# One core, a four-layer graph network: gate products in split float32r, longer staging loads, a new step order

**Profile.** How to read it: one execution, slowest core, us unless ns; L and a number is a source line. 1 busy time by engine, 2 the same in 40 slices (tenths; PEclk the granted TensorE clock), 3 DMA queues, 4 the chain that set the end, 5 groups by cost and what they waited for, 6 DMA issues and landing times.

```text
span 1372.4 us, 17822 instructions
## 1 busy us (share of the span) xinstructions
PE 1181.4 (86%) x5840; PEld 656.6 (48%) x5840; DVE 1012.6 (74%) x2441; ACT 805.1 (59%) x1553; POOL 301.8 (22%) x342
## 2 busy tenths in 40 slices
PE   2446899898989999898989999898989999898876
PEld 2223364555545464545545453645545453644343
DVE  1337587988979696988879696988879696976741
ACT  2225558484756657584856667584857667572522
POOL 4202031311404031311304031312303031300101
PEclk9667799999999999999999999999999999998989
DMA  4050604224060605123050606033060606041100
GB/s 119 1 107 1 139 1 73 75 43 97 10 138 9 139 9 95 52 52 88 22 127 9 139 9 121 26 57 83 31 117 9 138 9 131 9 64 37 39 8 8
DMA packets 82477, 83.76 MB, mean 61 GB/s; under 512 B 8144, under 2 KB 66000, under 8 KB 82384
## 3 DMA queue, kind: packets, MB, share of 16 engines
q1 hardware_dynamic: 82384, 82.61, 28.3%
HBM read 65.42 MB, written 16.78 MB: 60 GB/s over the span
## 4 chain that ended last, share of the span: by engine, by line
PE 47%; DVE 35%; ACT 8%; issue 5%; DMA 2%; POOL 2%; SPq 1%; POOLq 0%; DVEq 0%; ACTq 0%
DVE maxes L599 13%; PE p_out L1018 7%; PE p_exp L1005 6%; PE p_max L997 4%; PE p_conv L1188 3%; PE p_out L1188 3%; ACT pr L832 3%; PE p_f L1094 3%; PE p_out L1181 3%; DVE f_stat L582 2%; PE p_f L1086 2%; DVE pr L623 2%; PE p_conv L1156 2%; PE p_conv L1157 2%; PE p_conv L1158 2%
## 5 line engine op out<-in xcount | busy, mean ns | idle before, releaser
L599 DVE TENSOR_REDUCE maxes<-p_max 128x1 f32<-128x512 f32 x512 | 326.0, 680 | 127.1 <-PE p_max L997 126.4
L623 DVE SCALAR_TENSOR_TENSOR pr<-adj_T,pr 128x1024 f32<-128x1024 f32 x256 | 302.6, 1218 | 20.3 <-ACT pr L832 20.2
L832 ACT ACTIVATE pr<-p_exp 128x512 f32<-128x512 f32 x512 | 277.6, 596 | 60.7 <-PE p_exp L1005 57.5
L997 PE MATMUL p_max<-k_st,q_st 96*128 96x512 bf16 x512 | 175.0, 398 | 51.6 <-DVE maxes L599 30.6
L1005 PE MATMUL p_exp<-q_st,k_st 99*128 99x512 bf16 x512 | 167.8, 386 | 17.6 <-ACT pr L832 14.8
L1018 PE MATMUL p_out<-pr,vals 128*32 128x512 f32 x1024 | 137.6, 613 | 3.0 <-ACT o_T L848 3.0
L1156 PE MATMUL p_conv<-conv_h,w_conv2h 128*128 128x512 f32 x272 | 131.9, 485 | 3.4 <-DVE conv_l L740 3.4
L997 PEld LDWEIGHTS p_max<-k_st,q_st 96*128 96x128 bf16 x512 | 49.0, 99 | 139.3 <-DVE maxes L599 93.9
L506 POOL TENSOR_SCALAR t_var<-t_mom 128x4 f32<-128x4 f32 x16 | 3.7, 230 | 491.3 <-DVE t_mom L586 491.3
L1005 PEld LDWEIGHTS p_exp<-q_st,k_st 99*128 99x128 bf16 x512 | 45.9, 98 | 134.2 <-ACT pr L832 101.6
L1157 PE MATMUL p_conv<-conv_h,w_conv2l 128*128 128x512 f32 x272 | 108.4, 399 | 0.0
(11 more groups left out here) (178 smaller groups left out, 2000.2 us busy)
## 6 DMA issues: line engine op xcount, KB each, us to landing
adj_T<-adj_t SPq DMA_DIRECT2D x16, 1024.0 KB, 8.0
mask_T<-adj_t SPq DMA_DIRECT2D x16, 1024.0 KB, 10.5
q_st<-q_dram SPq DMA_DIRECT2D x96, 128.0 KB, 4.8
k_st<-k_dram SPq DMA_DIRECT2D x96, 128.0 KB, 8.0
q_dram<-q_part SPq DMA_DIRECT2D x16, 384.0 KB, 2.6
k_dram<-k_part SPq DMA_DIRECT2D x16, 384.0 KB, 3.1
x_in<-x SPq DMA_DIRECT2D x16, 256.0 KB, 9.2
out<-x SPq DMA_DIRECT2D x16, 256.0 KB, 2.4
```

Of the source, the lines that this page charges most:

```text
L599: dve.tensor_reduce(maxes[:, h, 2 * half + b:2 * half + b + 1], p_max[:, b, :], AX.X, ALU.max).then_inc(s_mx, 1)
L623: dve.scalar_tensor_tensor(out=pr[:, r, :, :], in0=adj_T[:, att.par, t, :].unsqueeze(1).to_broadcast([P, 2, N]), scalar=ADJ_EPS, in1=pr[:, ...
L832: act.activation(pr[:, k % RING, b, :], p_exp[:, b, :], ACT.Exp).then_inc(s_e, 1)
L997: pe.matmul(p_max[:, b, :], q_st[0:SCORE_ROWS, att.par, h, qb * P:qb * P + P], k_st[0:SCORE_ROWS, att.par, h, :], start=True, stop=True).t ...
```

**Timings so far.**

| what | value |
|---|---|
| time, median of 3 runs | 1371.98 us (1367.77 to 1372.86) |
| the profiled execution's own time | 1374.17 us |
| its span in the trace | 1372.4 us |
| TensorE busy (PE) | 1181.4 us, 86% |
| VectorE busy (DVE) | 1012.6 us, 74% |
| ScalarE busy (ACT) | 805.1 us, 59% |
| GpSimd busy (POOL) | 301.8 us, 22% |
| mean granted TensorE clock | 0.953 of full speed |
| chain that ended last, by engine | PE 47%, DVE 35%, ACT 8%, issue 5%, DMA 2%, POOL 2% |

**Computes.**

```python
h = relu(layernorm(x));  x = x + gcn(h, adj)
h = relu(layernorm(x));  x = x + laplacian_layer(h, adj)
h = relu(layernorm(x));  x = x + attention_8_heads(h, adj)
h = relu(layernorm(x));  x = x + layer3(h, adj)

def layer3(x, mask):
    x_conv = relu(bn2(conv17(relu(bn1(conv1(x))))) + x)
    s = x @ w_se.T + b_se                       # 3 columns
    A = exp(-squared_distance(s, s)) * mask
    x_nmp = A @ relu(x @ w_msg.T + b_msg)
    gi = concat([x_conv, x_nmp]) @ w_ih.T + b_ih
    gh = x @ w_hh.T + b_hh
    r = sigmoid(gi_r + gh_r);  z = sigmoid(gi_z + gh_z)
    n = tanh(gi_n + r * gh_n)
    return (1 - z) * n + z * x
```

**Modification.** The gates' weights are split once into float32r high and low parts, and so are their three inputs: ScalarE writes the high parts, GpSimd subtracts to get the low parts. Each of the nine float32 products becomes three float32r ones (high x high, low weight x high, high weight x low). The float32 weights are loaded into the ring of probabilities, the messages take the place of their embedding, and two more tiles share memory with others. The parts of q and k are reordered so that the six stacked copies come from three loads each in place of six, from a DRAM layout with one long run per row; each part is written as soon as it is ready. All slots and steps are renumbered.

```diff
-Q_PARTS = [0, 0, 1, 0, 2, 1]
-K_PARTS = [0, 1, 0, 2, 0, 1]
+Q_PARTS = [0, 0, 0, 1, 1, 2]
+K_PARTS = [0, 1, 2, 0, 1, 0]
+
+RUNS = [(0, 3), (3, 2), (5, 1)]
 SPLITS = len(Q_PARTS)
...
-    stats0=86, rstd0=89, shift0=94, relu0=92, turn0=0, hT0=1, seq=6, seqcopy=28, gcn=22, neg=31, x1=23,
-    degpow=58, degrs=47, stats1=24, rstd1=10, shift1=31, relu1=39, stats2=38, rstd2=19, scale2=38, turn2=44,
-    xnT=50, uv=45, vcopy=57, uscale=58, softin=57, soft=69, x2=63, x2b=73, stats3=72, rstd3=86, shift3=74,
-    relu3=74, turn3=73, hT3=75, qk=75, v=87, vcopy3=89, turnM0=39, splitM0=44, turnM1=63, splitM1=73,
-    outcopy0=88, outcopy1=99, outT=2, norm=2, turnY=10, yT=23, proj=14, x3=11, stats4=16, rstd4=0, shift4=18,
-    relu4=30, turn4=32, hT4=31, conv1=34, conv1relu=32, convsplit=27, emb=34, msg=39, parts=43, turnE=39,
-    copyE=44, nmpT=69, xconv=98, xrelu=88, grur=100, gater=110, gruz=97, gatez=105, gruh=103, gateh=122,
-    grun=105, nin=103, nact=123, new=107, back=120, x4=118,
+    tsplit=44, tlow=18, nmplow=114, xlow=114, stats0=75, rstd0=89, shift0=87, relu0=95, turn0=0, hT0=16, seq=17,
+    seqcopy=29, gcn=17, neg=32, x1=17, degpow=18, degrs=44, stats1=20, rstd1=15, shift1=23, relu1=51, stats2=28,
+    rstd2=16, scale2=16, turn2=43, xnT=53, uv=45, vcopy=54, uscale=55, softin=57, soft=70, x2=65, x2b=70,
+    stats3=70, rstd3=79, shift3=71, relu3=72, turn3=74, hT3=74, qk=75, v=92, vcopy3=89, turnM0=40, splitM0=31,
+    turnM1=68, splitM1=71, outcopy0=82, outcopy1=99, outT=1, norm=0, turnY=6, yT=22, proj=18, x3=4, stats4=5,
+    rstd4=14, shift4=11, relu4=31, turn4=32, hT4=44, conv1=35, conv1relu=47, convsplit=21, emb=27, msg=52,
+    parts=28, turnE=40, copyE=51, nmpT=70, xconv=97, xrelu=87, grur=100, gater=120, gruz=98, gatez=95, gruh=102,
+    gateh=121, grun=103, nin=102, nact=123, new=103, back=127, x4=111,
 )
 
 STEPS = dict(
-    max=(2, 3, 4, 7, 17, 28, 31, 35, 40, 44, 45, 46, 48, 51, 55, 60),
-    take=(1, 2, 3, 7, 18, 19, 25, 34, 45, 47, 48, 51, 53, 55, 57, 58),
-    scores=(47, 50, 54, 56, 59, 64, 69, 73, 74, 76, 82, 87, 88, 91, 99, 99),
-    exp=(59, 60, 60, 63, 64, 70, 70, 75, 76, 77, 84, 88, 88, 95, 99, 99),
-    probs=(53, 55, 61, 61, 75, 76, 79, 81, 83, 90, 99, 99, 99, 99, 99, 99),
-    use=(67, 67, 73, 73, 79, 81, 85, 85, 94, 96, 99, 99, 99, 99, 99, 99),
-    qpart=(76, 77, 78),
-    kpart=(76, 80, 87),
-    qrest=(77, 83),
-    krest=(82, 86),
-    agg=(16, 20, 21, 29),
-    lap=(49, 52, 54, 58),
-    colsum=(16, 28, 29, 30),
-    conv2=(35, 37, 37, 38, 38, 38, 39, 41, 44, 46, 65, 66, 71, 72, 73, 83, 89),
+    max=(0, 1, 2, 8, 20, 29, 33, 36, 41, 43, 44, 46, 47, 49, 53, 58),
+    take=(0, 0, 1, 3, 8, 13, 21, 25, 39, 39, 45, 52, 53, 53, 57, 63),
+    scores=(46, 49, 53, 55, 56, 61, 72, 74, 75, 76, 81, 84, 87, 93, 97, 98),
+    exp=(61, 64, 68, 68, 70, 71, 72, 74, 76, 78, 79, 83, 87, 87, 88, 91),
+    probs=(53, 53, 61, 63, 72, 74, 80, 81, 82, 83, 89, 96, 98, 98, 99, 99),
+    use=(69, 71, 72, 73, 78, 78, 83, 83, 95, 96, 96, 96, 97, 97, 99, 99),
+    qpart=(76, 78, 83),
+    kpart=(76, 79, 84),
+    qrest=(76, 85),
+    krest=(82, 85),
+    agg=(21, 23, 28, 32),
+    lap=(48, 51, 54, 55),
+    colsum=(24, 25, 26, 29),
+    conv2=(36, 39, 39, 40, 40, 40, 40, 40, 41, 43, 63, 64, 67, 73, 74, 85, 89),
     dist=(42, 44),
-    near=(44, 50),
-    mask=(63, 63, 64, 65),
-    nmp=(61, 61, 61, 63),
+    near=(52, 53),
+    mask=(23, 57, 61, 63),
+    nmp=(57, 58, 59, 60),
...
-        w_gru = sb("w_gru", [P, 3, 3 * D])
+        w_gruh = sb("w_gruh", [P, 3, 3 * D], F32R)
+        w_grul = sb("w_grul", [P, 3, 3 * D], F32R)
...
-        v_lap = sb("v_lap", [P, NT, D])
+        v_lap = gcn_pre
...
+        t_high = sb("t_high", [P, N], F32R)
+        t_low = sb("t_low", [P, N], F32R)
...
-        nmp_T = sb("nmp_T", [P, N])
+        nmp_high = sb("nmp_high", [P, N], F32R)
+        nmp_low = sb("nmp_low", [P, N], F32R)
         y_T = sb("y_T", [P, N])
+        nmp_T = y_T
...
+        w_gru = pr[:, :, :, :].rearrange("p a b n -> p (a b n)")[:, TAPS * D:(TAPS + 9) * D].rearrange(
+            "p (k n) -> p k n", n=3 * D)
+
+
+        q_dram = nc.dram_tensor("q_dram", [2, 3, HD, HEADS * N], BF16).ap()
+        k_dram = nc.dram_tensor("k_dram", [2, 3, HD, HEADS * N], BF16).ap()
...
+            def write_part(dram, part):
+                return sp.dma_start(dram.rearrange("d (h n) -> h d n", h=HEADS), part)
...
-                    wait_alone(sp, s_qs, front.count(3, 3), s_passed_sp)
-                    sp.dma_start(q_dram[front.par].rearrange("a p n -> p a n"), q_part[:, :, :]).then_inc(s_qd, 16)
-                    wait_alone(sp, s_ks, front.count(3, 3), s_passed_sp)
-                    sp.dma_start(k_dram[front.par].rearrange("a p n -> p a n"), k_part[:, :, :]).then_inc(s_kd, 16)
+                    for part in range(3):
+                        wait_alone(sp, s_qs, front.count(3, part + 1), s_passed_sp)
+                        write_part(q_dram[front.par, part], q_part[:, part, :]).then_inc(s_qd[part], 16)
+                        wait_alone(sp, s_ks, front.count(3, part + 1), s_passed_sp)
+                        write_part(k_dram[front.par, part], k_part[:, part, :]).then_inc(s_kd[part], 16)
 
                     wait_alone(sp, s_ep, (front - 2).count(2 * EXPS, 2 * EXPS), s_passed_sp)
-                    wait_alone(sp, s_qd, front.count(16, 16), s_passed_sp)
-                    for s, part in enumerate(Q_PARTS):
-                        sp.dma_start(q_st[HD * s:HD * s + HD, front.par, :, :],
-                                     q_dram[front.par, part].rearrange("(h d) n -> d h n", d=HD)
+                    for run, (first, count) in enumerate(RUNS):
+                        wait_alone(sp, s_qd[run], front.count(16, 16), s_passed_sp)
+                        sp.dma_start(q_st[HD * first:HD * (first + count), front.par, :, :],
+                                     q_dram[front.par, run].unsqueeze(0).to_broadcast([count, HD, HEADS * N])
                                      ).then_inc(s_qst[front.par], 16)
-                    wait_alone(sp, s_kd, front.count(16, 16), s_passed_sp)
-                    for s, part in enumerate(K_PARTS):
-                        sp.dma_start(k_st[HD * s:HD * s + HD, front.par, :, :],
-                                     k_dram[front.par, part].rearrange("(h d) n -> d h n", d=HD)
-                                     ).then_inc(s_kst[front.par], 16)
+                    for part in range(3):
+                        wait_alone(sp, s_kd[part], front.count(16, 16), s_passed_sp)
+                    for first, count in RUNS:
+                        sp.dma_start(k_st[HD * first:HD * (first + count), front.par, :, :],
+                                     k_dram[front.par, 0:count]).then_inc(s_kst[front.par], 16)
...
+                        if at == SLOT["tlow"]:
+                            pool.wait_ge(s_tsp, tail.count(1, 1))
+                            pool.tensor_tensor(t_low[:, :], t_hT[:, :], t_high[:, :].bitcast(F32), ALU.subtract
+                                               ).then_inc(s_tl, 1)
+                        if at == SLOT["nmplow"]:
+                            pool.wait_ge(s_nmp, tail.count(1, 1))
+                            pool.tensor_tensor(nmp_low[:, :], nmp_T[:, :], nmp_high[:, :].bitcast(F32), ALU.subtract
+                                               ).then_inc(s_nl, 1)
+                        if at == SLOT["xlow"]:
+                            pool.wait_ge(s_xc, tail.count(1, 1))
+                            pool.tensor_tensor(conv_l[:, PAD:PAD + N], xconv_T[:, :],
+                                               conv_h[:, PAD:PAD + N].bitcast(F32), ALU.subtract).then_inc(s_xl, 1)
...
+                dve.tensor_copy(w_gruh[:, :, :], w_gru).then_inc(s_bnv, 1)
+                dve.wait_ge(s_bnv, 8)
+                dve.tensor_tensor(w_grul[:, :, :], w_gru, w_gruh[:, :, :].bitcast(F32), ALU.subtract).then_inc(s_bn, 1)
...
                         if at == SLOT["yT"]:
                             act.wait_ge(s_yTp, tail.count(1, 1))
+                            wait(act, s_nl, tail.count(1))
                             act.activation(y_T[:, :], p_exp[:, 0, :], ACT.Copy).then_inc(s_yT, 1)
...
+                        if at == SLOT["tsplit"]:
+                            act.wait_ge(s_thT, tail.count(1, 1))
+                            wait(act, s_gn, tail.count(1))
+                            wait(act, s_gh, tail.count(1))
+                            act.activation(t_high[:, :], t_hT[:, :], ACT.Copy).then_inc(s_tsp, 1)
...
                         if at == SLOT["nmpT"]:
                             act.wait_ge(s_np, tail.count(1, 1))
-                            act.activation(nmp_T[:, :], p_out[:, :], ACT.Copy).then_inc(s_nmp, 1)
+                            act.activation(nmp_T[:, :], p_out[:, :], ACT.Copy)
+                            act.activation(nmp_high[:, :], p_out[:, :], ACT.Copy).then_inc(s_nmp, 1)
```

(62 more changed lines are left out.)

**Predicted.** TensorE was taken to bound the steady state, busy 62.8 of 67 us. 1372 - 27 + 5 (exposed latency, start, drain), less a few us for the order, gave about 1346 us, 8 times in 10 between 1322 and 1370.

**After the run.** Slower: a run takes 15.2% more time than it did.

The changed kernel takes 1578.78 us (median of 4 runs, 1570.45 to 1585.28) against 1369.88 us before (median of 4): ratio 1.1524, 95% interval 1.1459 to 1.1588. It is 15% slower.

A forecast was written before the change was run, and what follows sets the result against it.

The forecast's parts named there:

- The step that failed: Staging of q and k: loads seldom end a wait now, so their fewer, longer transfers are given nothing.
- The second term that failed: New order of slots and steps: a few us of gain at most.
- The shorter gate products: TensorE's nine gate products a graph: about 8.4 to 6.3 us, saving 22 us on the chain, 33 if all count.
- The rival that was named: TensorE waits at each graph's first gate, 30 us against 22 saved, order no help: about 1382 us; slower by over 0.5%: 0.10.
- the room on ScalarE and GpSimd: Per graph, three more ScalarE passes of about 0.6 us and three GpSimd subtractions of about 1.28 us; both engines have room.

**Why the prediction was wrong.**

I forecast 1346 us, 1.7% faster than before; the kernel takes 1578.8 us, 15% slower.

**The main cause: two of q's three new loads run on only three and two of the sixteen DMA engines.** A load whose source repeats a part three (two) times has an outermost dimension of 3 (2). The trace shows three, then two packets of 8 KB in flight where a spread load has about 15, and the load of q takes 18.3 us. TensorE idles 14.9 us at the end of an iteration for it, the last 2.5 us of them for the shares of k's loads that stand in line behind q's on the same engines. With the same rows in the same packets brought by six loads of 16 rows the load takes 6.1 us and the kernel 1420.8 us: 158 of the 209 us are gone. With q spread but k's parts pulled apart by one unused row, so that its loads became narrow, the loss was back whole, 1589.7 us, though no load read a row twice. The narrow staging put alone into the kernel before made it 1537.9 us.

**The step that failed** was that the staging loads seldom end a wait, so their fewer, longer transfers could be given nothing. They ended hardly any wait because 14.7 us of TensorE's work, just enough, lay between their issue and the first product that reads them (idle there: 0.34 us). That is a margin of nothing: in that iteration k's last load landed at 624.28 us and the product began at 624.37, so any longer load shows at once. I looked at the length of the runs and at the number of loads, and not at how many engines a load can use.

**The second term that failed** was the new order, given a few us of gain. It sets the next graph's first score product ahead of a transposition and of the nine products of gate r, so TensorE runs out of work 7.7 us behind the issue of the loads. Even spread loads, all landed 13.1 us behind it, leave it idle for 5.5 us a graph, and then at half the clock (granted 0.50 from 641.4 to 647.2 us). With the reloads left out, and all else as with the spread loads, the kernel takes 1313.5 us in place of 1420.8: up to 107 us hang on that wait, more than the 49 us by which the spread kernel is slower than the one before. That run also leaves out the loads' traffic, and the old order was not run without reloads, so the new order's own share of the 107 us is not shown. In the old order the spread loads cost nothing (1362.0 us with the old gates, ratio 0.9925).

**The shorter gate products: right in direction, too large.** The forecast was that nine float32r products in place of three float32 ones save 0.7 us a gate, 22 to 33 us in all. With the loads spread, going back to float32 products, with the splits still made, cost 15.4 us. Gate z took 2.33 us split and 2.74 us as float32, 0.4 us less. Gate r follows the wait, at a lowered clock (granted 0.50 and 0.60 in one iteration), and took 3.7 us split and 4.4 us as float32 on average, both more than the 2.81 us of the float32 gate in the kernel before. What the split is worth in the new order with its own passes counted, no run shows.

**The rival that was named was not what made it slower, but it was real.** It was that TensorE would stand at the first gate of each graph for the low part of the convolution's result, 30 us in all. In the new order TensorE waited for that low part 3.6 us in the whole run. In the old order, with the loads spread, it waited 41.7 us, and the split gates made the kernel 50 us slower (1412.2 against 1362.0 us). So the new order did take away the wait that I priced at 30 us, and took on another, for q and k.

**Not counted at all** was that the GpSimd subtractions lengthen work of VectorE that runs beside them. Against the splits I had set only the room on ScalarE and GpSimd. In the old order VectorE was busy 33.6 us longer with the split gates than without; in the changed kernel its product with the adjacency took 319.5 us in all for 302.6. How much of this lies on the path isn't shown.

**What to carry to other kernels.**

Ask of every DMA on how many engines it can run, before asking how long its runs are: an outermost dimension of 2 or 3, from a repeat or from parts that don't lie end to end, leaves most engines out of the transfer. A transfer that ends no wait may be just covered: compare its time with the work between its issue and its first reader, and again whenever the order changes. Price a new order by what it uncovers, not only by what it hides.

**What was not expected of the hardware.**

Between two kernels that differ in one unused row between DRAM parts (8 KB apart) lie 169 us (1420.8 and 1589.7): parts that lie end to end were spread over the engines as one run of rows, the others were not.

A VectorE product of two SBUF operands of 128x8 took 4.89 us when it began with four GpSimd products in a row (4.94 us together). The Trainium skill, page "SBUF — State Buffer", section "Who interferes with whom", says that a VectorE instruction with two SBUF inputs contends with a GpSimd one that reads SBUF, and that the order of issue decides which of them is blocked. The trace agrees that it was held, but for all four that stood in line; in the kernel before it began with the same four and took 1.23 us, the time of one. What makes the difference is open. The old order with split gates shows the same beside a single GpSimd subtraction of 1.3 us: a layer-norm step of 128x4 took 1.23 us fourteen times, where it took 0.16 us with float32 gates.

TensorE's granted clock was 1.00 ahead of a gap of 14.9 us without any matmul and 0.50 (1.2 of 2.4 GHz) from 627 to 632 us, around its end. Gate r, which runs there, took 3.43 us, though gate z with the same number of products took about 2.3 us ahead of the gap. Over fourteen such gaps of 14.8 to 16.7 us it took 2.95 to 4.40 us, and behind gaps of only 5.4 to 5.9 us, in the kernel with spread loads, as much, 3.1 to 4.2 us.
